# Two token routings and a residual stage rearranged in a two-layer attention and mixture-of-experts kernel

### Which function is being tuned?

```python
x = x + xattn0(layernorm(x), ctx)                    # 16 heads, softmax over a short context
x = x + moe0(layernorm(x), router_w, w_in, ...)      # top 2 of 8 experts, hidden width 256
x = x + (layernorm(x) @ W1.T + mean(ctx @ W2.T) + b) # the second layer's mixing, linear
x = x + moe1(layernorm(x), router_w, w1, ...)        # top 2 of 8 experts, hidden width 1024

# a moe, in essence
probs = softmax(x @ router + router_b)
top_p, top_e = top_k(probs, 2)
y = sum over the two chosen e:  top_p * (gelu(x @ w1[e].T + b1[e]) @ w2[e].T + b2[e])
```

### What does the change do?

Both routings: the gates (ScalarE's exponentials, their sums, reciprocals and products) are computed before the counts are read instead of after the slots; the one-hots of both choices of a token lie interleaved, and all operands of their comparisons are 16-bit with two adjacent elements innermost; the token numbers, in 16 bits, are multiplied in by VectorE where GpSimd did it. In layer 1 the first slot's expert weights are copied before the first slot's transposed rows instead of after. In the middle the offset of each layer norm (minus mean times inverse root) moves from GpSimd to VectorE, one operation for both norms of a step; GpSimd keeps the powers, one for both norms; ScalarE moves the transposed columns of the first norm ahead of the two roundings to 16 bits.

```diff
         first8 = sb("first8", [P, E], F32)
-        iota_r = sb("iota_r", [P, P], F16)
-        tokens = sb("tokens", [P, NT, 2], F32)
+        iota_r = sb("iota_r", [P, P, 2], F16)
+        tokens = sb("tokens", [P, NT, 2], F16)
         ctx_bias = sb("ctx_bias", [P, NB, 2, D], F16)
...
+        pairs = rv[:, 0:2, :, :].rearrange("p n b k -> p (n b k)")
+        rows2_rstd, rows2_off = pairs[:, 0:4], pairs[:, 4:8]
+        pairs = mv[:, 0:2, :, :].rearrange("p n b k -> p (n b k)")
+        rows2_mv = pairs.rearrange("p (b o k) -> p b o k", b=2, o=2)
+        rows2_var = rv[:, 2, :, :].rearrange("p b k -> p (b k)")
...
                         allow_small_or_imprecise_dtypes=True))
-            g.iota(iota_r[:, :], pattern=[[1, P]], base=0, channel_multiplier=0,
+            g.iota(iota_r[:, :, :], pattern=[[1, P], [0, 2]], base=0, channel_multiplier=0,
                    allow_small_or_imprecise_dtypes=True).then_inc(sem("consts_ready"), 1)
...
-            def rstd_both(a, b):
-                for o, i in ((ln2, a), (ln3, b)):
-                    pool.wait_ge(o.var, i + 1)
-                    if i >= 2:
-                        pool.wait_ge(o.full, i - 1)
-                at2, at3 = 4 * ln2.n + 2 * (a % 2), 4 * ln3.n + 2 * (b % 2)
-                rf, mf = (w.rearrange("p n b k -> p (n b k)") for w in (rv[:, :, :, :], mv[:, :, :, :]))
-                link(g.tensor_tensor(rf[:, at2:at3 + 1:at3 - at2], mf[:, at2 + 1:at3 + 2:at3 - at2],
-                                     neghalf[:, 0:1].to_broadcast([P, 2]), ALU.pow))
-                for o, i in ((ln2, a), (ln3, b)):
-                    r = rv[:, o.n, i % 2, :]
-                    g.tensor_scalar(r[:, 1:2], mv[:, o.n, i % 2, 0:1], r[:, 0:1], -1.0, ALU.mult, ALU.mult).then_inc(
-                        o.rstd, 1)
+            def power(n):
+                pool.wait_ge(sem("variances"), n + 1)
+                at = 2 * (n % 2)
+                g.tensor_tensor(rows2_rstd[:, at:at + 2], rows2_var[:, at:at + 2], neghalf[:, 0:1].to_broadcast([P, 2]),
+                                ALU.pow).then_inc(sem("powers"), 1)
...
-            def number_tokens(layer):
-                NQ = NQS[layer]
-                at_q = routes[layer][:, 128:128 + NT * NQ].bitcast(F16).rearrange("p (n q) -> p n q", q=NQ)
-                num = tokens[:, :, :].rearrange("p t c -> p (t c)")[:, :, None].to_broadcast([P, 2 * NT, NQ])
-                pool.wait_ge(sem("tiles_hot"), layer + 1)
-                g.tensor_tensor(at_q, at_q, num, ALU.mult).then_inc(sem("places"), 1)
...
                     gather_y(0, s, yg)
-                if 0 <= s - 5 and s - 2 < NT:
-                    rstd_both(s - 2, s - 5)
-                elif 0 <= s - 5:
-                    rstd(ln3, s - 5)
-                elif 0 <= s - 2:
-                    rstd(ln2, s - 2)
+                if s >= 2:
+                    power(s - 2)
             slot_rows(1)
...
+            def norm_later(o, i, n):
+                act.wait_ge(sem("offsets"), n + 1)
+                if i >= 2:
+                    act.wait_ge(o.lo, i - 1)
+                k = 2 * (n % 2) + o.n - 2
+                s_.activation(o.full32[:, i % 2, :], X[:, i, :], ACT.Identity, bias=rows2_off[:, k:k + 1],
+                              scale=rows2_rstd[:, k:k + 1]).then_inc(o.full, 1)
...
             def route(layer):
-                act.wait_ge(sem("route_shift"), layer + 1)
+                act.wait_ge(sem("route_shift"), 2 * layer + 1)
                 r = routes[layer]
-                s_.activation(r[:, 0:NT * E], r[:, 0:NT * E], ACT.Exp).then_inc(sem("route_exp"), 1)
+                s_.activation(r[:, 7 * P:7 * P + NT * E], r[:, 0:NT * E], ACT.Exp).then_inc(sem("route_exp"), 1)
+                act.wait_ge(sem("route_shift"), 2 * layer + 2)
                 s_.activation(r[:, 1152:1152 + NT], r[:, 1152:1152 + NT], ACT.Exp).then_inc(sem("route_exp"), 1)
...
             route(0)
-            act.wait_ge(sem("gates_ready"), 1)
+            act.wait_ge(sem("routed"), 1)
             for s in range(NSLOTS[0] + 1):
...
                 if 0 <= s - 5 < NT:
-                    norm(ln3, s - 5)
+                    norm_later(ln3, s - 5, s - 2)
                 if 0 <= s - 2 < NT:
-                    norm(ln2, s - 2)
+                    norm_later(ln2, s - 2, s - 2)
+                if 0 <= s - 3 < NT:
+                    columns(ln2, s - 3, "linear_done")
                 if 0 <= s - 5 < NT:
...
                     norm_hi(ln2, s - 2)
-                if 0 <= s - 3 < NT:
-                    columns(ln2, s - 3, "linear_done")
                 if 0 <= s - 6 < NT:
...
                 f8 = first8[:, None, :].to_broadcast([P, NT, E])
-                for c, m in enumerate((m1, m2)):
-                    link(v.tensor_reduce(m, cur, axis=AX.X, op=ALU.max))
-                    link(v.tensor_tensor(te(cand), cur, m[:, :, None].to_broadcast([P, NT, E]), ALU.is_equal))
-                    link(v.tensor_tensor(te(cand), te(cand), f8, ALU.mult))
-                    link(v.tensor_reduce(best, te(cand), axis=AX.X, op=ALU.max))
-                    link(v.tensor_tensor(te(oh[c]), f8, best[:, :, None].to_broadcast([P, NT, E]), ALU.is_equal))
-                    if c == 0:
-                        link(v.scalar_tensor_tensor(out=te(masked), in0=te(oh[0]), scalar=NEG, in1=cur,
-                                                    op0=ALU.mult, op1=ALU.add))
-                        cur = te(masked)
+                def all_experts(m):
+                    return m[:, :, None].to_broadcast([P, NT, E])
+                link(v.tensor_reduce(m1, cur, axis=AX.X, op=ALU.max))
+                v.tensor_tensor(te(ex), cur, all_experts(m1), ALU.subtract).then_inc(sem("route_shift"), 1)
+                dve.wait_ge(sem("route_shift"), 2 * layer + 1)
+                link(v.scalar_tensor_tensor(out=te(cand), in0=te(ex), scalar=0.0, in1=f8, op0=ALU.is_equal, op1=ALU.mult))
+                link(v.tensor_reduce(best, te(cand), axis=AX.X, op=ALU.max))
+                link(v.tensor_tensor(te(oh[0]), f8, all_experts(best), ALU.is_equal))
+                link(v.scalar_tensor_tensor(out=te(masked), in0=te(oh[0]), scalar=NEG, in1=cur, op0=ALU.mult, op1=ALU.add))
+                link(v.tensor_reduce(m2, te(masked), axis=AX.X, op=ALU.max))
+                link(v.tensor_tensor(te(cand), te(masked), all_experts(m2), ALU.is_equal))
+                v.tensor_tensor(m2, m2, m1, ALU.subtract).then_inc(sem("route_shift"), 1)
+                link(v.tensor_tensor(te(cand), te(cand), f8, ALU.mult))
+                link(v.tensor_reduce(best, te(cand), axis=AX.X, op=ALU.max))
+                link(v.tensor_tensor(te(oh[1]), f8, all_experts(best), ALU.is_equal))
                 v.tensor_tensor(hot, oh[0], oh[1], ALU.add).then_inc(sem("hot"), 1)
-                link(v.tensor_tensor(te(ex), lg[:, :, :], m1[:, :, None].to_broadcast([P, NT, E]), ALU.subtract))
-                v.tensor_tensor(m2, m2, m1, ALU.subtract).then_inc(sem("route_shift"), 1)
+                sums = counts[:, 48:64]
+                dve.wait_ge(sem("route_exp"), 2 * layer + 2)
+                link(v.tensor_reduce(sums, te(cut(7)), axis=AX.X, op=ALU.add))
+                if layer == 0:
+                    link(v.reciprocal(gates[:, 0, :], sums))
+                    v.tensor_tensor(gates[:, 1, :], gates[:, 0, :], m2, ALU.mult).then_inc(sem("gates_ready"), 1)
+                else:
+                    link(v.reciprocal(token_gates[:, :, 0], sums))
+                    v.scalar_tensor_tensor(out=token_gates[:, :, 1], in0=m2, scalar=-1.0, in1=token_gates[:, :, 0],
+                                           op0=ALU.add, op1=ALU.mult).then_inc(sem("gates_ready"), 1)
...
-                rr, qq = (r[:, k:k + 2 * NT] for k in (1280, 1312))
-                sv = slots[:, :, :].rearrange("p t c -> p (t c)")
-                link(v.tensor_scalar(hot[:, 0:2 * NT].bitcast(U32), sv, P - 1, None, ALU.bitwise_and))
-                link(v.tensor_scalar(tot[:, 0:2 * NT].bitcast(U32), sv, P.bit_length() - 1, None, ALU.logical_shift_right))
-                link(v.tensor_copy(rr, hot[:, 0:2 * NT].bitcast(U32)))
-                link(v.tensor_copy(qq, tot[:, 0:2 * NT].bitcast(U32)))
-                def gate_tokens(layer):
-                    dve.wait_ge(sem("route_exp"), 2 * layer + 2)
-                    link(v.tensor_reduce(best, te(ex), axis=AX.X, op=ALU.add))
-                    if layer == 0:
-                        link(v.reciprocal(gates[:, 0, :], best))
-                        v.tensor_tensor(gates[:, 1, :], gates[:, 0, :], m2, ALU.mult).then_inc(sem("gates_ready"), 1)
-                    else:
-                        link(v.reciprocal(token_gates[:, :, 0], best))
-                        v.scalar_tensor_tensor(out=token_gates[:, :, 1], in0=m2, scalar=-1.0, in1=token_gates[:, :, 0],
-                                               op0=ALU.add, op1=ALU.mult).then_inc(sem("gates_ready"), 1)
```

(93 more changed lines are left out.)

### What does the profiler show before the change?

One profiled execution on the slowest core, in us unless ns is written; L12 is line 12 of the kernel. 1 busy time (PEld: TensorE's weight loads), 2 busy tenths in 40 slices (PEclk: granted clock), 3 DMA queues, 4 the chain that ended last, 5 costly groups with the idle time before them and its releaser, 6 DMA issues.

```text
span 713.6 us, 17861 instructions
## 1 busy us (share of the span) xinstructions
PE 554.5 (78%) x6572; PEld 503.1 (70%) x6572; DVE 547.0 (77%) x1057; ACT 376.0 (53%) x556; POOL 392.8 (55%) x358
## 2 busy tenths in 40 slices
PE   6798999999996514998742646129999999999990
PEld 5797989898884403776631435129999999999990
DVE  3678999999987683887656777668888888888860
ACT  1664677677765404997633667304444444444440
POOL 7056798888985326655217885042455444544331
PEclk9899999999998956999985578559999999999996
DMA  8301021212112325996843331421233322233221
GB/s 294 116 2 56 6 74 39 76 39 76 59 54 75 94 77 169 268 314 205 241 168 107 97 97 60 141 40 37 47 46 50 55 49 47 47 52 54 34 25 21
DMA packets 38757, 64.36 MB, mean 90 GB/s; under 512 B 7665, under 2 KB 28786, under 8 KB 38418
## 3 DMA queue, kind: packets, MB, share of 16 engines
q1 hardware_dynamic: 27442, 42.71, 18.6%
q0 software_dynamic: 11232, 20.50, 14.7%
HBM read 45.74 MB, written 17.45 MB: 89 GB/s over the span
## 4 chain that ended last, share of the span: by engine, by line
PE 50%; DVE 20%; issue 8%; ACT 8%; POOL 6%; DMA 6%; DVEq 0%; ACTq 0%; SPq 0%; POOLq 0%
PE banks L1320 46%; PE banks L1527 2%; POOL wb_region L610 2%; DMA sorted_y<-slot_region 2%; DVE w_region L975 1%; DVE heads L967 1%; ACT w_region L652 1%; DMA out<-slot_region,lg 1%; POOL rv L522 1%; DVE w_region L929 1%; DVE heads L950 1%; DVE w_region L1137 1%; DVE w_region L980 1%; DVE w_region L957 1%; DVE slot_region L1209 1%
## 5 line engine op out<-in xcount | busy, mean ns | idle before, releaser
L1320 PE MATMUL banks<-w_region 128*128 128x128 f16 (+6 forms) x1964 | 163.9, 242 | 25.5 <-POOL w_region L569 12.1
L1320 PEld LDWEIGHTS banks<-w_region 128*128 128x128 f16 (+3 forms) x1964 | 150.0, 118 | 34.8 <-POOL w_region L569 12.4
L623 POOL DMA_INDIRECT out<-slot_region,lg x39 | 65.5, 1681 | 113.5 <-ACT slot_region L826 107.2
L1320 PE MATMUL banks<-w_region,wb_region 128*128 (+1 forms) x1000 | 119.8, 277 | 6.8 <-DMA wb_region<-wk 6.6
L1320 PE MATMUL banks<-slot_region,staging 128*128 128x128 f16 x1872 | 112.6, 221 | 0.8 <-DVE staging L1182 0.7
L1320 PEld LDWEIGHTS banks<-w_region,wb_region 128*128 128x128 f16 (+1 forms) x1000 | 100.7, 107 | 17.3 <-issue 7.4
L788 ACT ACTIVATE wb_region<-wb_region 128x1024 f32<-128x1024 f32 x39 | 41.3, 1058 | 135.9 <-DVE wb_region L1191 135.9
L1320 PEld LDWEIGHTS banks<-slot_region,staging 128*128 128x128 f16 x1872 | 107.9, 99 | 1.2 <-issue 1.1
L1182 DVE COPY staging<-w_region 128x2048 f16 x78 | 59.0, 758 | 35.9 <-PE banks L1320 35.2
L578 POOL DMA_INDIRECT slot_region<-normed_rows,index x46 | 47.7, 1038 | 32.1 <-PE banks L1527 19.1
L1320 PE MATMUL banks<-wb_region,w_region 128*128 (+1 forms) x344 | 50.5, 296 | 10.4 <-DVE slot_region L1209 10.2
(11 more groups left out here) (241 smaller groups left out, 1078.3 us busy)
## 6 DMA issues: line engine op xcount, KB each, us to landing
staging<-w_t SPq DMA_DIRECT2D x24, 512.0 KB, 4.9
sorted_y<-slot_region SPq DMA_DIRECT2D x23, 256.0 KB, 5.8
w_region<-w_t SPq DMA_DIRECT2D x8, 512.0 KB, 5.8
x_res<-x SPq DMA_DIRECT2D x4, 512.0 KB, 10.2
staging<-w_in SPq DMA_DIRECT2D x4, 512.0 KB, 3.8
normed_rows<-w_region SPq DMA_DIRECT2D x16, 128.0 KB, 1.7
staging<-w_out SPq DMA_DIRECT2D x4, 512.0 KB, 3.7
gated_rows<-wb_region SPq DMA_DIRECT2D x16, 128.0 KB, 2.3
```

The costliest lines, as they stand in the source:

```text
L623: g.indirect_dma_start(out=out, out_offset=bass.IndirectOffsetOnAxis(ap=back[:, j:j + 1], axis=0), in_=m.y[:, j % m.YB, 0, :], in_offset=N ...
L1320: return t.matmul(o, a, b, start=start, stop=stop)
```

### How long did it take before?

| | |
|---|---|
| median of 3 executions | 717.56 us (714.95 to 719.95) |
| the profiled execution's own time | 715.36 us |
| its span in the trace | 713.6 us |
| mean granted TensorE clock | 0.896 |
| busy: TensorE matmul, VectorE, ScalarE, GpSimd | 78%, 77%, 53%, 55% |
| stages by the trace: attention until | about 250 us |
| routing 0, until the first gather is issued | about 270 us |
| slots of layer 0 until | about 371 us |
| middle until | about 451 us |
| routing 1, until the first gather is issued | about 474 us |
| slots of layer 1 until | the end |

### Did it help?

Change in run time: -2.3%.

The changed kernel takes 699.9 us (median), the kernel before 717.69 us in the same series; the ratio is 0.977 with a 95% interval of 0.9739 to 0.9801, so 14 to 19 us are gone. The profiled execution of the changed kernel took 700.99 us, its span is 699.3 us.

The account below looks back on a forecast made before the run. The prediction took VectorE to bound both routings and GpSimd's in-order program the middle. Savings of 4.6 + 4.4 + 1.3 + 6 = 16.3 us off 717.56, rounded down for returning waits, gave 702.5 us, between 697 and 709.

Parts of the forecast that it names:

- the middle: Middle: with offsets and a gap off GpSimd, steps go from 3.93 to 3.5 us, some 16 steps saving 6 us.
- the first slot's weights: Layer 1's first slot: copying its weights while its gather is under way hides two copies of 0.72 us, saving 1.3 us.
- The routings: Faster 16-bit comparisons without GpSimd beside them save 4.6 us in routing 0; with the gates moved, 4.4 us in routing 1.
- the pair of comparisons: Routings: two one-hot comparisons, 6.95 us beside GpSimd's multiplication, 4.5 undisturbed, would take about 2.3 us in 16 bits.
- The gates cost nothing ahead of the counts: Routings: gates computed ahead of the counts cost almost nothing, as VectorE waits for the counts there anyway.
- The forecast's doubt: Middle: VectorE now waits for each power and ScalarE's norms for VectorE, so a step takes 3.5 us, not about 3.3.
- The strongest way to a slower kernel: Pairs run no faster, multiplications add 1.5 us per routing, middle steps at 4.5 us: 727 us; slower by over 1%: 0.03.
- the ring of power, offset and norm: Middle, in the slower case: a new ring of GpSimd, VectorE and ScalarE steps at 4.5 us.
- The 1.2 us taken off the sum of 16.3 us: Slot loops: the summed saving of 16.3 us was rounded down for waits that return there, giving 702.5 us.

### Why was the prediction right?

The forecast was 702.5 us, 15.1 us less than before; the kernel takes 699.9 us against 717.69 us before, 17.8 us less. Its terms came to 16.3 us and measured 15.95 us, in part because two misses cancel: the middle gave 0.6 us more than its term and the first slot's weights 0.6 us less.

The main cause of the outcome: the two engine programs that bound three stretches became shorter. In both routings VectorE reaches the slot index 4.3 and 4.4 us earlier, by comparisons at nearly twice the rate and without a wait behind GpSimd; in the middle GpSimd lost the offsets from its in-order program, and a step takes 3.45 us in place of 3.93, 6.6 us in all. With 0.7 us before the second layer's first product this makes 15.95 us by the traces, inside the 14 to 19 us of the timed ratio. The other 1.8 us between the medians cannot be tied to an edit: stretches without one vary by as much from trace to trace.

**The routings, forecast at 4.6 and 4.4 us.** The mechanism and the sizes held: 4.31 and 4.36. All of it lies between the start of the first one-hot comparison and the operation behind the last: 8.48 and 8.29 us before and 4.07 and 3.84 after; what stands ahead of them is 0.1 us longer and what follows is the same. Two parts were separated on the chip. With one operand of the one-hot comparisons kept in 32 bits each of them takes 2.28 us as before, against 1.22 with all operands in 16 bits, and the routings are 2.9 and 2.8 us longer. With only the multiplication by token numbers returned to GpSimd the routings are 1.5 and 1.2 us longer, because a comparison on VectorE and that multiplication take turns. The Trainium skill, VectorE: DVE Perf Modes, section "Side-by-side: where the cycles go for N=2048 bf16", gives 2293 ns for 2048 elements at one element a cycle and 1224 at two; the traces agree with 2282 and 1217 ns. Losses of 2.9 + 1.5 and 2.8 + 1.2 come close to the whole gains, but the two parts were undone one at a time and need not add up. No run undid the gates' move alone. In routing 1 before, the gates stood from 464.29 to 466.79 us between the comparisons, 2.50 us; what their move is worth by itself is not shown, for with GpSimd multiplying again and the gates ahead, a comparison there waited instead (3294 ns in place of 1217).

**How GpSimd disturbed VectorE.** The forecast took the 6.95 us for the pair of comparisons beside GpSimd's multiplication, against 4.5 us without it, as a disturbance and named no cause. It is a wait: of the pair in the kernel before one comparison took 2282 ns and the other 4742, ending 2.15 us after GpSimd was done. The gate operation of 1.87 us on 16 columns was the same wait: it began at 464.88 us and GpSimd's multiplication ended at 464.45 + 2.27 = 466.72, 0.03 us before the gate operation did. Alone, moved ahead, it takes 0.175 us. The two lines in the kernel before:

```profile
464.45 2.27 POOL L569 TENSOR_TENSOR slot_region<-slot_region,tokens 128x1248 f16<-128x1248 f16 x1 [15.83 <-DVE slot_region L1131]
...
464.88 1.87 DVE L1126 SCALAR_TENSOR_TENSOR gates<-slot_region,gates 128x16 f32<-128x16 f32 x1
```

The Trainium skill, SBUF — State Buffer, section "SBUF: two separate sides", calls the ports that VectorE and GpSimd share "an exclusive lock, not a bandwidth split", taken also by a VectorE operation with two SBUF inputs against a GpSimd operation that reads SBUF; by that rule the second comparison of the pair waits out the multiplication, and the 4742 ns agree with it.

**The gates cost nothing ahead of the counts, as forecast.** In routing 1, from the routing's first operation to the counting product took 3.91 us before and 3.99 after, and from there to the read of the counts 1.26 us both times.

**The middle, forecast at 6 us with a step of 3.5.** The step came to 3.45 us and the middle from 81.45 to 74.89. In the kernel before, GpSimd went from the second gather of a step to the next power, at 400.17 us, without a wait for VectorE:

```profile
399.19 0.95 POOL L610 DMA_INDIRECT wb_region<-sorted_y,slots  x1 [0.30 <-issue]
```

With the offsets alone returned to GpSimd the step is 3.83 us, the middle 82.32 and the kernel 707.42 us; with ScalarE's order alone undone the middle stays at 74.51 and the kernel takes 701.67. So the offsets on GpSimd were the cost, as forecast, and the reordering on ScalarE brings nothing. The size has some luck in it: the forecast took 0.43 us off each of some 16 steps, which is 6.9 us, and put it at 6, while ten full steps lost 5.6 us together and the ends of the middle the rest. What the offsets cost VectorE is as small as hoped: it waits 0.28 us for the power in a step. The forecast's doubt, that VectorE waits for each power, is still what sets the new step: the power's 0.89 us and VectorE's work from the offset to the next variances, 400.74 to 403.17 us, follow each other, and GpSimd's own program is now about 0.1 us shorter than this ring. It shows behind the last gather, where GpSimd sits idle for 2.55 us of a step and the powers still follow each other at 3.44 us (from 423.97) and 3.42 us:

```profile
427.41 0.87 POOL L526 TENSOR_TENSOR rv<-rv,neghalf 128x2 f32<-128x2 f32 x1 [2.55 <-DVE rv L1309]
430.83 0.88 POOL L526 TENSOR_TENSOR rv<-rv,neghalf 128x2 f32<-128x2 f32 x1 [2.55 <-DVE rv L1309]
```

**The first slot's weights, forecast at 1.3 us.** This term was mis-sized: it measured 0.72 us against the kernel before, and 0.4 against a run with only that order undone. The forecast counted two copies of 0.72 us as bare. TensorE needs only the first to begin, and with the weights ready it waits for the second row tile's gather, whose transposes stand before the first product in its program. Beside the copies that gather's issue also takes longer, 1.17 us in place of 0.95.

**The strongest way to a slower kernel** was that comparisons in pairs run no faster and that the ring of power, offset and norm makes a step of 4.5 us. Neither occurred: a comparison takes 1.22 us, and the ring, which does set the step, 3.45 us.

**The 1.2 us taken off the sum of 16.3 us for waits that return in the slot loops** cannot be tied to anything: the loop of layer 0 grew by 1.13 us in the changed kernel's trace, but the same loop took between 100.7 and 104.7 us in experiments that do not edit it.

### What carries over to other kernels?

Look for small operations that take far longer than their size on VectorE (1.87 us for 16 columns) and read what GpSimd does at that moment: here, with two operands in SBUF on the one and a multiplication on the other, the later one waited for the end of the other, and moving the work onto VectorE was cheaper than running it "in parallel": with the multiplication on GpSimd a routing took 1.2 to 1.5 us longer. An index one-hot can be laid out with both choices adjacent so that every operand, the broadcast one included, has two neighbouring 16-bit elements innermost; in these runs one 32-bit operand forfeited the shorter time. In a pipeline, add up the in-order program of the engine that also issues gathers: half a microsecond of arithmetic there was worth about as much of every step (ten steps took 39.74 us with it and 34.43 without). Then add up the next engine's: here the two were level afterwards, and where GpSimd had no gathers left to issue the step stayed at 3.4 us, so taking the gathers off GpSimd too would win next to nothing in this stage (not run).

### What did the runs show of the hardware that was not expected?

GpSimd and VectorE do not slow each other evenly in these traces: the operation that started first ran at its own time (1217 and 2282 ns), and the later one was longer by about what was left of the other (4742 and 3668 ns for the later comparison). A broadcast operand with only two adjacent 16-bit elements innermost, repeated 128 times, is enough for the shorter time of 1217 ns for 2048 elements.
